# One slot-major feature buffer for all samples in a DLRM interaction and tower kernel

**Profiler page.** The page is one execution under the profiler, slowest core; times in us unless marked ns, Lnnn a source line. Parts: engine busy times, 40 slices in busy tenths (PEclk is TensorE's granted clock), DMA queues, the critical chain, the costliest instruction groups (busy, mean ns, idle before and its releaser), DMA issues.

```text
span 166.9 us, 3559 instructions
## 1 busy us (share of the span) xinstructions
PE 113.3 (68%) x1444; PEld 90.4 (54%) x1444; DVE 64.6 (39%) x148; ACT 75.7 (45%) x156; POOL 77.4 (46%) x72
## 2 busy tenths in 40 slices
PE   0089999999997818521110000799998998789994
PEld 0066655467753518311000000799997998589892
DVE  4085766876566291000100000049840173105611
ACT  3285767986999350002030000245566367526321
POOL 3787778878877887777777771000000000000000
PEclk9999999999999985555555555589999999969999
DMA  4997677687997431212112111000000000000000
GB/s 111 217 207 215 191 196 163 202 209 199 265 213 241 114 101 48 52 47 63 49 47 63 47 47 31 0 4 4 4 0 4 4 4 0 0 4 4 4 0 0
DMA packets 6218, 14.08 MB, mean 84 GB/s; under 512 B 1963, under 2 KB 2387, under 8 KB 6056
## 3 DMA queue, kind: packets, MB, share of 16 engines
q1 hardware_dynamic: 4028, 9.41, 21.5%
q0 software_dynamic: 2176, 4.46, 11.0%
HBM read 13.87 MB, written 0.00 MB: 83 GB/s over the span
## 4 chain that ended last, share of the span: by engine, by line
PE 36%; issue 27%; DMA 19%; DVE 10%; SPq 4%; ACT 3%; DVEq 0%; ACTq 0%
PE gram L335 21%; DMA rows<-w_second_dram 10%; DMA ids_bc<-ids_onehot_dram 9%; PE gram L348 9%; DVE onehot L537 4%; PE layer L361 3%; PE turned L316 2%; DVE table_lo L540 2%; DVE z L555 1%; ACT z L461 1%; PE layer L370 1%; SPq L239 1%; SPq L240 1%; ACT feats_b L454 1%; DVE feats_a L546 1%
## 5 line engine op out<-in xcount | busy, mean ns | idle before, releaser
L278 POOL DMA_INDIRECT rows<-tbl_dram,ids_sb x68 | 77.2, 1135 | 23.0 <-issue 20.4
L335 PE MATMUL gram<-feats_a 128*27 128x27 f32 x512 | 20.7, 202 | 35.6 <-issue 32.0
L555 DVE COPY_PREDICATED z<-mask_sb,gram 27x128 f32<-27x128 int32 (+1 forms) x64 | 17.8, 278 | 59.8 <-ACT z L461 43.1
L461 ACT ACTIVATE z<-gram 27x128 f32<-27x128 f32 (+1 forms) x64 | 16.4, 256 | 51.4 <-PE gram L335 33.9
L335 PEld LDWEIGHTS gram<-feats_a 128*27 128x27 f32 x512 | 17.6, 118 | 39.0 <-issue 34.9
L301 PE MATMUL gram<-onehot,table_hi 125*128 125x512 f32 x72 | 25.5, 476 | 10.1 <-DVE onehot L537 9.0
L537 DVE TENSOR_SCALAR onehot<-ids_bc,const_sb 125x512 fp32r<-125x512 int32 x54 | 22.5, 486 | 18.6 <-DMA ids_bc<-ids_onehot_dram 15.9
L301 PEld LDWEIGHTS gram<-onehot,table_hi 125*128 125x128 f32 x72 | 13.6, 199 | 19.8 <-DVE onehot L537 11.8
L305 PE MATMUL gram<-onehot,table_lo 125*128 125x512 f32 x72 | 19.5, 414 | 1.3 <-DVE table_lo L540 1.2
L305 PEld LDWEIGHTS gram<-onehot,table_lo 125*128 125x128 f32 x72 | 13.5, 196 | 7.5 <-DVE table_lo L540 4.2
L435 ACT ACTIVATE distance<-ids_bc,const_sb 125x512 f32<-125x512 int32 x18 | 12.0, 717 | 10.0 <-DMA ids_bc<-ids_onehot_dram 7.8
(11 more groups left out here) (21 smaller groups left out, 46.6 us busy)
## 6 DMA issues: line engine op xcount, KB each, us to landing
table_raw<-small_tables_dram SPq DMA_DIRECT2D x9, 448.0 KB
ids_bc<-ids_onehot_dram SPq DMA_DIRECT2D x9, 250.0 KB
rows<-tbl_dram,ids_sb POOLq DMA_INDIRECT x68
w<-w_first_dram SPq DMA_DIRECT2D x1, 1024.0 KB
w_sb<-w_dram SPq DMA_DIRECT2D x1, 512.0 KB
table_raw<-small_tables_dram SPq DMA_DIRECT2D x9, 52.0 KB
fixed_t<-dense_t_dram SPq DMA_DIRECT2D x1, 256.0 KB
rows<-w_second_dram SPq DMA_DIRECT2D x1, 128.0 KB
```

Source lines behind the costliest of these rows:

```text
L278: pool.indirect_dma_start(rows[:, t, n, :], None, tables[f], bass.IndirectOffsetOnAxis(ap=ids_sb[:, t, n:n + 1], axis=0),).then_inc(rows_l ...
L335: last = pe.matmul(gram[STRIP * j:STRIP * j + SLOTS, 2 * (t % 2) + k, column * SLOTS:(column + 1) * SLOTS], vectors, vectors, start=True, ...
L461: last = act.activation(z_view(t, q, j), column_view(t, q, j, HALF), ACT.Copy)
L555: last = dve.copy_predicated(z_view(t, q, j), mask, column_view(t, q, j, 0))
```

**Timings so far.**

- median of 3 runs: 169.97 us (168.86 to 170.19)
- profiled execution: 169.3 us, its span 166.9 us
- TensorE matmuls busy: 113.3 us (68% of the span)
- VectorE, ScalarE, GpSimd busy: 64.6, 75.7, 77.4 us
- chain that ended last: PE 36%, issue 27%, DMA 19%, DVE 10%
- pair matmuls (L335): 1024 records, two for each of the 512 samples
- of these, after 105.7 us: 407 to 118.2 us, then 128 + 128 + 256

**Computes.**

```python
e = stack([tbl_f[ids[:, f]] for f in range(26)], axis=1)          # 512 samples, 26 tables, 128 wide
combined = concatenate([dense[:, None, :], e], axis=1)            # 512 x 27 x 128
inter = einsum('bfd,bgd->bfg', combined, combined)                # per sample, 27 x 27
z = concatenate([dense, inter[:, iu, ju]], axis=1)                # upper triangle, 351 pairs
h = concatenate([z, dense], axis=1)                               # 607 wide
h = maximum(h @ W_top1 + b_top1, 0)                               # 607 -> 512
h = maximum(h @ W_top2 + b_top2, 0)                               # 512 -> 256
y = h @ W_top3                                                    # 512 samples, 1 value each
```

**Patch.** The two per-tile buffers and `fixed_t` become one buffer `feats` of [128, 27 slots, 512 samples]. The products and the dense features are written straight to their slots, VectorE's copies (`fixed_slots`, six instructions) and their semaphore go, and the waits for a free buffer go with them. ScalarE's turned copies write 128 adjacent samples of up to four slots. The pair matmul of a sample reads its 27 columns, weights and moving data alike, 512 elements (2 KB) apart. `y_row` lies in a buffer that is free by then.

```diff
--- before.py
+++ after.py
@@ -137,8 +137,7 @@
         ids_bc = sb("ids_bc", [CHUNK_ROWS, BUFFERS, BATCH], I32)
         distance = sb("distance", [CHUNK_ROWS, ACT_CHUNKS, BATCH])
         onehot = sb("onehot", [CHUNK_ROWS, BUFFERS, CHUNKS, BATCH], F32R)
-        fixed_t = sb("fixed_t", [P, FIXED, BATCH])
-        feats = [sb(f"feats_{b}", [P, P * SLOTS]) for b in "ab"]
+        feats = sb("feats", [P, SLOTS, BATCH])
         z = sb("z", [P, TILES, KTILES, P])
         w1 = sb("w1", [P, KTILES, NEURONS_1])
         w2_sb = sb("w2_sb", [P, NT_1, NEURONS_2])
@@ -147,7 +146,7 @@
         mask_sb = sb("mask_sb", [P, KTILES], I32)
         h1 = sb("h1", [P, NT_1, P])
         h2 = sb("h2", [P, NT_2, P])
-        y_row = sb("y_row", [1, BATCH])
+        y_row = distance[0:1, 0, :]
         warm_up = sb("warm_up", [1, 2])
 
         identity = const_sb[:, 0:P]
@@ -188,7 +187,6 @@
         rows_landed = [[sem(f"rows_{t}_{g}") for g in range(len(GROUPS))] for t in range(TILES)]
         turned_full = sem("turned_full")
         turned_read = sem("turned_read")
-        feats_fixed = sem("feats_fixed")
         gram_unit = sem("gram_unit")
         z_copied = sem("z_copied")
         z_merged = sem("z_merged")
@@ -205,10 +203,6 @@
 
         wait_carrier = sem("wait_carrier")
 
-        def slots(t, first, count):
-
-            return feats[t % 2][:, :].rearrange("p (s f) -> p f s", f=SLOTS)[:, first:first + count, :]
-
         def column_view(t, q, j, first_col):
 
             b = t % 2
@@ -255,7 +249,7 @@
             sp.wait_ge(w1_more_cleared, 1)
             for strip, kts in DENSE_STRIPS:
                 sp.dma_start(w1_more[strip, kts, :], w1_second[strip, kts, :]).then_inc(w1_loaded, 16)
-            sp.dma_start(fixed_t[:, 0, :], dense_t).then_inc(dense_loaded, 16)
+            sp.dma_start(feats[:, 0, :], dense_t).then_inc(dense_loaded, 16)
             sp.dma_start(mask_sb[:, :], pair_mask).then_inc(mask_loaded, 16)
             for strip, kts in DENSE_STRIPS:
                 sp.dma_start(z[strip, :, kts, :], dense_rows[strip, :, kts, :]).then_inc(z_dense, 16)
@@ -317,7 +311,7 @@
                     last.then_inc(turned_full, 1)
 
             def pairs(t, units=range(UNITS), interleaved=False):
-                pe.wait_ge(feats_fixed, (4 if t < 2 else t + 3))
+                pe.wait_ge(dense_loaded, 16)
                 pe.wait_ge(turned_read, (t + 1) * len(GROUPS))
                 if t < 2:
                     for b in range(BUFFERS):
@@ -331,7 +325,7 @@
                         k, column = divmod(i, PER_BANK)
                         for j in group:
                             sample = UNIT_SAMPLES * j + i
-                            vectors = feats[t % 2][:, sample * SLOTS:(sample + 1) * SLOTS]
+                            vectors = feats[:, :, t * P + sample]
                             last = pe.matmul(
                                 gram[STRIP * j:STRIP * j + SLOTS, 2 * (t % 2) + k,
                                      column * SLOTS:(column + 1) * SLOTS],
@@ -441,18 +435,16 @@
 
             def copy_product(v, b):
                 act.wait_ge(product_done[b], v + 2)
-                act.activation(fixed_t[:, bass.ds(BUFFERS * v + b + 1, 1), :], gram[:, b, :].unsqueeze(1), ACT.Copy
+                act.activation(feats[:, bass.ds(BUFFERS * v + b + 1, 1), :], gram[:, b, :].unsqueeze(1), ACT.Copy
                                ).then_inc(product_copied[b], 1)
 
             def copy_turned(t, groups):
                 for g in groups:
                     n = t * len(GROUPS) + g
-                    if t >= 2:
-                        act.wait_ge(gram_unit, (t - 1) * UNITS)
                     act.wait_ge(turned_full, n + 1)
                     first = FIXED + GATHERED.index(GROUPS[g][0])
-                    act.activation(slots(t, first, len(GROUPS[g])), turned[n % 2][:, 0:len(GROUPS[g]), :], ACT.Copy
-                                   ).then_inc(turned_read, 1)
+                    act.activation(feats[:, first:first + len(GROUPS[g]), t * P:(t + 1) * P],
+                                   turned[n % 2][:, 0:len(GROUPS[g]), :], ACT.Copy).then_inc(turned_read, 1)
 
             def copy_columns(t, units=range(UNITS)):
                 for j in units:
@@ -540,12 +532,6 @@
                 dve.tensor_tensor(table_lo[:, b], table_raw[:, b], table_hi[:, b].bitcast(F32), ALU.subtract
                                   ).then_inc(lo_done[b], 1)
 
-            def fixed_slots(t, first, count):
-                if t >= 2:
-                    dve.wait_ge(gram_unit, (t - 1) * UNITS)
-                dve.tensor_copy(slots(t, first, count), fixed_t[:, first:first + count, t * P:(t + 1) * P]
-                                ).then_inc(feats_fixed, 1)
-
             def merge_columns(t):
                 for j in range(UNITS):
                     dve.wait_ge(z_copied, t * UNITS + j + 1)
@@ -573,20 +559,10 @@
 
             dve.wait_ge(w1_loaded, 16 * (1 + len(DENSE_STRIPS)))
             dve.tensor_tensor(w1[:, :, :], w1[:, :, :], w1_more, ALU.add).then_inc(w1_summed, 1)
-            dve.wait_ge(dense_loaded, 16)
-            for b in range(BUFFERS):
-                dve.wait_ge(product_copied[b], ROUNDS + (b < BUFFERS - 1))
-            fixed_slots(0, 0, FIXED - 1)
-            fixed_slots(1, 0, FIXED - 1)
-            dve.wait_ge(product_copied[BUFFERS - 1], ROUNDS + 1)
-            fixed_slots(0, FIXED - 1, 1)
-            fixed_slots(1, FIXED - 1, 1)
             dve.wait_ge(mask_loaded, 16)
             dve.wait_ge(params_loaded, 16)
             merge_columns(0)
-            fixed_slots(2, 0, FIXED)
             merge_columns(1)
-            fixed_slots(3, 0, FIXED)
             relu_1(0)
             relu_2(0)
             relu_1(1)
```

**Estimate beforehand.** The prediction took GpSimd's gathers as the bound during TensorE's starved issue, then TensorE's own work (pairs, layers, turned copies between them): 170.0 - 1.5 (gathers) - 1.9 (turned copies) = 166.6 us, range 163.5 to 186.

**Effect.** New time over old: 1.1226, so slower.

| | before | after |
|---|---|---|
| median | 170.31 us | 190.37 us |
| ratio of after to before | | 1.1226, 95% interval 1.1173 to 1.128 |
| profiled execution and its span | 169.3, 166.9 us | 191.36, 189.3 us |
| TensorE matmuls busy | 113.3 us | 141.1 us |
| VectorE, ScalarE, GpSimd busy | 64.6, 75.7, 77.4 us | 59.1, 67.3, 76.2 us |

The ratio is taken over fast runs alone, without one of 186.9 us of the kernel before, so it is not exactly the quotient of the medians. The kernel became 12% slower. Time was forecast to fall by 3.4 us and it rose by 20. Of the engines that the page lists, only TensorE got busier.

What follows compares the result with a forecast made beforehand.

Steps and rivals of the forecast that it cites:

- The step that failed: Pair matmuls: noninterleaved records start every 30 ns for 27 columns, so distant operand reads may be hidden, at no added time.
- the likeliest case: Whole kernel: distant pair reads hidden, gathers and turned copies gain, 166.6 us; faster by over 1% at chance 0.53.
- the less likely case: Pair matmuls: TensorE pays about double for single elements, as ScalarE's writes do; about 185 us, slower by over 1% 0.36.
- the slower case: Whole kernel slower by over 1%, chance 0.36: pair matmuls pay for single-element reads, 18 us more, about 185 us.
- The way to the other side: After 105.7 us, some 919 TensorE records cost 20 ns more each, 18 us, about 185 us; slower by over 1% 0.36.
- The gathers, forecast 1.5 us: GpSimd gathers beside the weight sum and first copy: without VectorE's copies they end about 1.5 us sooner.
- The bound of the stall: TensorE's issue trickle, 86 to 105.7 us, bounded by the gathers' end; starting pairs some 3 us sooner buys almost nothing.
- The turned copies, forecast 1.9 us: ScalarE's turned copies in the tail: contiguous writes drop 1222 ns towards 578, three copies at 0.64, 1.9 us saved.

**Why the prediction was wrong.**

**The main cause.** The pair matmuls read both operands as single float32 elements 2 KB apart, and TensorE pays for that. At the full clock one record of a pair matmul took 27.8 ns before and 60.5 after, and the pair stretches behind the stall grew by 24.4 us in all, while the profiled span grew by 22.4 and the median time by 20 (170.31 to 190.37 us). With the same kernel reading 27 adjacent elements instead (other values, all else kept) the record went back to 27.8 ns and the kernel to 164.46 us, against 168.69 for the kernel before on that chip.

**The step that failed.** The prediction said that records of 27 columns start every 30 ns, over 1 ns a column, "so a read of one element per line may be hidden", and built the likeliest case on it. A record with one distant operand takes 48.5 ns, 1.8 ns a column, and with two 60.5. The pace of adjacent reads told how fast TensorE goes then, and nothing of how slow the other kind of read is; no row of the trace showed TensorE reading that way. The one row that had such an access, ScalarE's copy writing elements 108 bytes apart at 1222 ns against 578, was used for the gain, and for the price only in the less likely case.

**Its two parts.** The larger comes between a distance of 8 bytes and one of 16: elements 8 bytes apart cost nothing (164.66 us for the kernel), elements 16 bytes apart take 50.8 ns a record (182.61 us), and the buffer padded to 2064 bytes a slot takes 50.9 (181.48 us). The smaller is 2048 bytes exactly, 9.6 ns a record more, about 9 us of the kernel, and it was seen with both operands so far apart; with one operand 2048 bytes apart and the other adjacent the record took 48.5 ns. Why that distance costs more was not tested further. The larger part fits a page. The Trainium skill ("Advanced Engine Details and Errata", section Memory Cachelines) has SBUF, where both operands lie, in lines of 16 bytes and asks for at least two accesses to a line for full speed. The runs agree with it: two float32 elements to a line are free, one costs 23 ns a record of 27 columns. They do not single it out, since no distance between 8 and 16 bytes was run. By that rule the slower case would have been the likelier one.

**The way to the other side** was named: TensorE pays for single elements about double, as ScalarE's writes do, 919 records at 20 ns more, 185 us. Its term was too small, and by its own words: double of a record every 30 ns is 30 ns more, 27.6 us and 194 us. The same 919 records took 24.4 us more, 26.6 ns each: 32.7 at the full clock without interleaving, 17 in the interleaved half, and less where the clock was low. In the profiled runs the sum then closes: 169.3 + 24.4, less some 2 us that the change gave back, is 191.7, and 191.36 was measured. 20.7 ns is what one distant operand costs, and here both are distant. The mechanism stood in the text with a chance of 0.36, and the upper bound of 186 us missed the 190.4.

**The gathers, forecast 1.5 us.** The prediction put down to VectorE's copies 0.54 us of the gather behind the weight sum and about half of the 1.88 us that the gather beside it took too long. The first held: without the copies it took 0.94 us instead of 1.49. "About half" was too much. In six kernels without the copies the gather beside the weight sum ended 0.8 us after the sum did, whether it ran beside it for 1.1 us or for 1.95; in the kernel before it ended 1.23 us after this sum:

```profile
57.85 2.29 DVE L575 TENSOR_TENSOR w<-w,rows 128x2048 f32<-128x2048 f32 x1 [2.94 <-DMA rows<-w_second_dram]
```

So about 0.4 us were the copies', 1.0 us in all, and while the sum runs the gather gets next to nothing done. The last gather ended 1.5 us sooner (99.19 against 100.67), 0.5 of which it was ahead already when the weight sum began, and the stall 1.3 us sooner; over six kernels of the new layout, one profile each, it ended 0.3 to 1.4 us sooner than before. The Trainium skill ("VectorE: DVE Perf Modes", section Two Vector instructions with no wait between them) says that a VectorE instruction with two SBUF inputs reads the second through an interface shared with GpSimd, as does one with a single input in a two-port mode. The trace agrees as far as both the weight sum, with its two inputs, and the copies stretched gathers, 0.94 us when undisturbed; whether the copies ran in such a mode, and that the interface is the reason, no run here shows.

**The bound of the stall.** That starting the pairs 3.5 us sooner buys almost nothing held: 404 records were left behind the stall instead of 407. With adjacent operands 370 were left and with those 8 bytes apart 353, and they took 0.3 and 1.0 us less than the 407. The stall ended 5.1 us after the last gather before the change, and 5.3, 5.5 and 3.2 us after it in the changed kernel, with both operands adjacent, and in a run whose last gathers came 13 us later. Its end moves with the gathers; no run took them away, and why TensorE's issue trickles beside them stays open.

**The turned copies, forecast 1.9 us.** They went from 1222 to 595 ns, as forecast. With the distant reads taken away, the stretch to tile 2's pairs was 0.5 us shorter and that to tile 3's 1.1 us: 1.6 us in all. In the changed kernel itself the second was only 0.2 us shorter (9.79 against 9.95): TensorE, slower with tile 2's pairs, still had layers and transposes to do, and no longer waited for the copies into `z`. With adjacent operands another 1.4 us came that was in no term: the granted clock was 1.00 through tile 3's pairs, where it had been 0.80. The wait ahead of them was shorter, 1.5 us instead of 2.6, but that this is the reason is not shown: in the changed kernel the wait was as short, and the clock fell all the same. Without the distant reads the change would be worth 4.2 us (ratio 0.9733), against 3.4 forecast: the total is near, and a third of it is luck.

**What to carry to other kernels.**

Before a layout is turned so that TensorE reads a column of it, look at the distance between neighbouring elements of both operands: with float32 elements 16 bytes apart a small matmul took 1.8 times as long here, with 2048 bytes 2.2 times, and those at 8 bytes cost nothing. A copy that lies off the bounding engine can be the cheap way to pay for a layout: six VectorE copies of 6.4 us busy in all were exchanged for 24.4 us on TensorE. Where a trace shows an access to be slow on one engine, take its ratio for another engine's access of that kind until that is measured, and do not take it as hidden: here it was 2.1 for ScalarE's writes and 2.2 for TensorE's reads. This is one case; other engines may differ.

**What the runs showed of the hardware.**

- The weight load and the moving read are alike: 48.5 ns a record with either one distant, 60.5 with both at 2048 bytes, 50.9 at 2064.
- Two strips of the array still overlap when both read distant elements. The interleaved half of tile 2 took 4.04 us for 128 records after (31.6 ns each, half of 60.5), and 1.88 before (14.7, about half of 27.8). So with two strips at work no common limit showed: the price is paid in each strip's own stream. Interleaving all four units was not tried.
- The distant reads did not get faster with TensorE's clock. The first windows below are pairs of tiles 0 and 1 after the stall in the changed kernel, the others the same in the kernel before (start:end, length, busy time and records of TensorE and of its weight loads, clock, DMA share, GB/s). A distant record took 57 ns at a granted clock of 0.50 and 58 at 1.00; an adjacent one 43.5 ns at 0.51 and 26 at 1.00. So the price was some 13 ns at the lower clock and 32 at the full one; this and the 17 ns of the interleaved half are why the pairs lost 24.4 us and not 919 times 32.7 ns. (Padded to 2064 bytes a record took 49 ns at either clock.)

```profile
104.47:108.00 3.53, 3.52 (x62) 3.53 (x63) 0.50 0.00 0
112.00:128.05 16.05, 16.05 (x277) 15.94 (x275) 1.00 0.01 2
...
105.76:109.50 3.74, 3.74 (x86) 3.74 (x88) 0.51 0.00 0
109.50:118.12 8.62, 8.62 (x328) 8.51 (x325) 1.00 0.03 6
```

- A wait of some 2.6 us with little work before tile 3's pairs was followed by the lower clock (0.60 granted over the first 4.3 us). After one of about 1.5 us the clock was 1.00 through tile 3's pairs in all six test kernels, but in the changed kernel it was 1.00 for 3.5 us, then 0.57 for 4 us. What decides it stays open.
